# Two weight matrices loaded in column halves, and the first tile's last part taken in pairs of row blocks

### What does this kernel compute?

```python
xn = layernorm(x)
x  = x + attention(xn, q_w, k_w, v_w, o_w, o_b, unity_scale) + ffn(xn, W_r, W_k, W_v, mu_r, mu_k)

# ffn
x_prev = x shifted by one row, zeros in the first
xr = mu_r * x + (1 - mu_r) * x_prev
xk = mu_k * x + (1 - mu_k) * x_prev
r  = sigmoid(xr @ W_r.T)
k_act = square(relu(xk @ W_k.T))
out = r * (k_act @ W_v.T)
```

### Which lines change?

The two matrices of the last part are each loaded in two column halves, in the order wr_t first half, wv_t first half, wr_t second half, wv_t second half, each with a semaphore of its own. In tile 0 the last part goes in the order (block, half) = (0,0), (1,0), (0,1), (1,1), (2,0), (3,0), (2,1), (3,1); the other tiles keep (0,0), (0,1), (1,0), and so on. TensorE waits for each half where it first needs it. The store of a row block waits until both of its halves are done in the new order.

```diff
+    def gate_order(t):
+        if t == 0:
+            return [(f + g, half) for f in (0, 2) for half in range(2) for g in range(2)]
+        return [(f, half) for f in range(4) for half in range(2)]
+
+    def rows_gated(r):
+        t, f = divmod(r, 4)
+        return 8 * t + gate_order(t).index((f, 1)) + 1
...
-        for i, (dst, src) in enumerate(((wv, v_w), (wfk, wk_t), (wfr, wr_t), (wfv, wv_t))):
+        for i, (dst, src) in enumerate(((wv, v_w), (wfk, wk_t))):
             gp.dma_start(out=dst.rearrange("p (i m) -> p i m", i=8),
                          in_=src.rearrange("(i p) m -> p i m", p=128)).then_inc(w_ld[i], 16)
+        for half in range(2):
+            w = slice(512 * half, 512 * half + 512)
+            for dst, src, done in ((wfr, wr_t, wr_ld), (wfv, wv_t, wf_ld)):
+                gp.dma_start(out=dst.rearrange("p (i m) -> p i m", i=8)[:, :, w],
+                             in_=src.rearrange("(i p) m -> p i m", p=128)[:, :, w]).then_inc(done[half], 16)
...
-            gp.wait_ge(y_done, 2 * (r + 1))
+            gp.wait_ge(y_done, rows_gated(r))
...
-            if t == 0:
-                pe.wait_ge(w_ld[2], 16)
-                pe.wait_ge(w_ld[3], 16)
             pe.wait_ge(xr_done, 8 * (t + 1))
-            for f in range(4):
-                for half in range(2):
-                    n = 40 * t + 24 + 2 * (2 * f + half)
-                    w = slice(half * 512, (half + 1) * 512)
-                    group(n, ...).then_inc(r_ps, 1)
-                    if f == 0 and half == 0:
-                        pe.wait_ge(kact_done, 8 * (t + 1))
-                    group(n + 1, ...).then_inc(fv_ps, 1)
+            for j, (f, half) in enumerate(gate_order(t)):
+                n = 40 * t + 24 + 2 * j
+                w = slice(half * 512, (half + 1) * 512)
+                if t == 0 and f == 0:
+                    pe.wait_ge(wr_ld[half], 16)
+                group(n, ...).then_inc(r_ps, 1)
+                if t == 0 and f == 0:
+                    pe.wait_ge(wf_ld[half], 16)
+                if j == 0:
+                    pe.wait_ge(kact_done, 8 * (t + 1))
+                group(n + 1, ...).then_inc(fv_ps, 1)
```

More of the change, by code:

```diff
@@ L120, in build_nc @@
     wk_ld = [sem(f"wk_ld{i}") for i in range(2)]
-    w_ld = [sem(f"w_ld{i}") for i in range(4)]
+    w_ld = [sem(f"w_ld{i}") for i in range(2)]
+    wr_ld = [sem(f"wr_ld{i}") for i in range(2)]
+    wf_ld = [sem(f"wf_ld{i}") for i in range(2)]
     ones_set, us_exp, us_step, mu_done = sem("ones_set"), sem("us_exp"), sem("us_step"), sem("mu_done")
@@ L453, in vector_program @@
                     take_transposed(n1 + m - 1)
-            for f in range(4):
+            for j, (f, half) in enumerate(gate_order(t)):
                 r = 4 * t + f
-                for half in range(2):
[L457 to L466, removed]
+                n = 8 * t + j
+                xh = x2[r % 2][:, half * 512:(half + 1) * 512]
+                v.wait_ge(sig_done, n + 1)
+                v.wait_ge(fv_ps, n + 1)
+                v.tensor_mul(sig[n % 2], sig[n % 2],
+                             bank(group_bank(40 * t + 24 + 2 * j + 1))).then_inc(gate_done, 1)
+                v.wait_ge(gate_done, n + 1)
+                v.wait_ge(ob_added, r + 1)
+                v.tensor_tensor(xh, xh, sig[n % 2], ALU.add).then_inc(y_done, 1)
         def take_fill(n):
@@ L654, in tensor_program @@
                     transposes(n1 + m)
-            if t == 0:
-                pe.wait_ge(w_ld[2], 16)
-                pe.wait_ge(w_ld[3], 16)
             pe.wait_ge(xr_done, 8 * (t + 1))
-            for f in range(4):
-                for half in range(2):
-                    n = 40 * t + 24 + 2 * (2 * f + half)
-                    w = slice(half * 512, (half + 1) * 512)
-                    group(n, lambda i: xr[:, i * 512 + f * 128: i * 512 + (f + 1) * 128],
-                          lambda i: wfr[:, i * 1024:(i + 1) * 1024][:, w]).then_inc(r_ps, 1)
-                    if f == 0 and half == 0:
-                        pe.wait_ge(kact_done, 8 * (t + 1))
-                    group(n + 1, lambda i: kact[:, i * 512 + f * 128: i * 512 + (f + 1) * 128],
-                          lambda i: wfv[:, i * 1024:(i + 1) * 1024][:, w]).then_inc(fv_ps, 1)
+            for j, (f, half) in enumerate(gate_order(t)):
+                n = 40 * t + 24 + 2 * j
+                w = slice(half * 512, (half + 1) * 512)
+                if t == 0 and f == 0:
+                    pe.wait_ge(wr_ld[half], 16)
+                group(n, lambda i: xr[:, i * 512 + f * 128: i * 512 + (f + 1) * 128],
+                      lambda i: wfr[:, i * 1024:(i + 1) * 1024][:, w]).then_inc(r_ps, 1)
+                if t == 0 and f == 0:
+                    pe.wait_ge(wf_ld[half], 16)
+                if j == 0:
+                    pe.wait_ge(kact_done, 8 * (t + 1))
+                group(n + 1, lambda i: kact[:, i * 512 + f * 128: i * 512 + (f + 1) * 128],
+                      lambda i: wfv[:, i * 1024:(i + 1) * 1024][:, w]).then_inc(fv_ps, 1)
         def fill(n):
```

### What did one profiled run look like?

The page is one execution under the profiler, slowest core; times in us unless marked ns, Lnnn a source line. Parts: engine busy times, 40 slices in busy tenths (PEclk is TensorE's granted clock), DMA queues, the critical chain, the costliest instruction groups (busy, mean ns, idle before and its releaser), DMA issues.

```text
span 1399.6 us, 20687 instructions; the slowest of 8 cores (1393.5 to 1399.6 us)
## 1 busy us (share of the span) xinstructions
PE 1302.8 (93%) x6912; PEld 523.5 (37%) x6912; DVE 641.5 (46%) x965; ACT 878.5 (63%) x1168; POOL 127.7 (9%) x112
## 2 busy tenths in 40 slices
PE   2569999999999999996999999999999999999995
PEld 1234444444444444442333333333333333333332
DVE  6522838383838383442334444333344444333432
ACT  1222424242424242421999999999999999999991
POOL 3101111111212021121000000000000000000000
PEclk9889999999999999998999999999999999999998
DMA  8993424242525152653505014140141421402111
GB/s 193 187 172 105 163 87 181 84 184 78 189 73 195 59 209 78 145 184 113 106 1 153 31 56 128 61 152 31 46 138 46 126 73 46 137 31 91 61 46 75
DMA packets 58396, 151.09 MB, mean 108 GB/s; under 512 B 4420, under 2 KB 22852, under 8 KB 56248
## 3 DMA queue, kind: packets, MB, share of 16 engines
q1 hardware_dynamic: 40760, 101.53, 22.8%
q0 software_dynamic: 17536, 48.24, 13.2%
HBM read 106.76 MB, written 57.67 MB: 117 GB/s over the span
## 4 chain that ended last, share of the span: by engine, by line
PE 81%; ACT 7%; DMA 6%; issue 2%; another core or an unknown queue 1%; DVE 1%; POOL 1%; SPq 0%; ACTq 0%; DVEq 0%; POOLq 0%
PE ps L618 37%; PE ps L731 16%; PE ps L723 10%; PE ps L692 7%; PE ps L679 7%; ACT W L598 6%; DMA W<-v_w 3%; PE ps L745 1%; DMA B<-x 1%; PE ps L716 1%; PE ps L609 1%; DMA y_scr<-B 1%; ACT W L595 1%; DMA B<-xnT_scr 0%
## 5 line engine op out<-in xcount | busy, mean ns | idle before, releaser
L598 ACT ACTIVATE W<-ps 128x1024 bf16<-128x1024 f32 x512 | 501.8, 1025 | 15.4 <-PE ps L723 7.4
L618 PE MATMUL ps<-W,B 128*128 128x512 bf16 x1536 | 339.9, 383 | 29.4 <-DMA W<-v_w 14.1
L731 PE MATMUL ps<-W,vs 128*128 128x512 bf16 x1024 | 309.9, 384 | 1.5 <-ACT W L598 1.5
L618 PE MATMUL ps<-B,W 128*128 128x512 bf16 x1024 | 228.0, 381 | 5.4 <-DMA W<-k_w 5.4
L618 PEld LDWEIGHTS ps<-W,B 128*128 128x128 bf16 x1536 | 150.6, 98 | 213.3 <-issue 38.4
L484 DVE COPY W<-ps 128x512 f32<-128x512 f32 x64 | 44.3, 692 | 381.9 <-PE ps L731 381.9
L679 PE MATMUL ps<-B,W 128*128 128x512 bf16 x512 | 151.7, 389 | 9.6 <-DVE B L472 6.3
L692 PE MATMUL ps<-W 128*128 128x512 bf16 x512 | 151.2, 386 | 5.3 <-DVE W L492 5.3
L618 PEld LDWEIGHTS ps<-B,W 128*128 128x128 bf16 x1024 | 100.0, 98 | 124.6 <-issue 8.6
L574 ACT ACTIVATE B<-ps 128x512 f32<-128x512 f32 x64 | 38.2, 597 | 155.1 <-PE ps L618 143.6
L731 PEld LDWEIGHTS ps<-W,vs 128*128 128x128 bf16 x1024 | 63.6, 98 | 114.5 <-issue 93.5
(11 more groups left out here) (65 smaller groups left out, 998.6 us busy)
## 6 DMA issues: line engine op xcount, KB each, us to landing
B<-x SPq DMA_DIRECT2D x64, 512.0 KB, 6.2
y_scr<-B POOLq DMA_DIRECT2D x32, 512.0 KB, 3.4
B<-y_scr SPq DMA_DIRECT2D x32, 512.0 KB, 13.4
out<-B POOLq DMA_DIRECT2D x32, 512.0 KB, 2.9
B<-v_scr SPq DMA_DIRECT2D x30, 324.0 KB
v_scr<-B SPq DMA_DIRECT2D x24, 384.0 KB, 2.3
xnT_scr<-B SPq DMA_DIRECT2D x8, 1024.0 KB, 11.1
B<-xnT_scr SPq DMA_DIRECT2D x8, 1024.0 KB, 4.8
```

Of the source, the lines that this page charges most:

```text
L598: a.activation(pbuf[g % 4], src, AF.Exp).then_inc(e_done, 1)
L618: inst = pe.matmul(bank(group_bank(n)), weights(i), moving(i), start=(i == 0), stop=(i == 7))
L731: inst = pe.matmul(bank(4 + h), vs[:, g * 1536 + pr * 192 + 64 * h: g * 1536 + pr * 192 + 64 * h + 128], pbuf[g % 4][:, h * 512:(h + 1) * ...
```

### What were the times without the change?

| | |
|---|---|
| time, median of 3 runs | 1398.49 us (1397.3 to 1399.1) |
| the profiled execution's own time | 1401.15 us |
| its span, slowest core (core 1) | 1399.6 us |
| spans of all cores | 1393.5 to 1399.6 us |
| mean granted TensorE clock, by core | 0.979 to 0.983 |
| TensorE busy | 1302.8 us (93%) |
| ScalarE busy | 878.5 us (63%) |
| VectorE busy | 641.5 us (46%) |
| GpSimd busy | 127.7 us (9%) |
| moved by DMA | 151.09 MB |

### Faster or slower?

Change in run time: -0.51%.

The changed kernel took 1391.81 us (median of 6 runs), the kernel before beside it 1398.8 us; the ratio is 0.9949 with a 95% interval of 0.9935 to 0.9963. By the ratio that is 7.1 us less, by the medians 7.0. In a second sample it took 1390.95 us beside 1398.41, with the same ratio and interval. Medians are over all runs; the ratios leave disturbed executions out.

A forecast was written before the change was run, and what follows sets the result against it. Where the change acts, the weight load was taken as the bound. Five groups done in the idle time, less packet cost and a 1.3 us wait, leave 7.7 us, say 7.3 kept: 1391.2 us, range 1388.6 to 1395.2.

The forecast's parts named there:

- main step: Tile 0, last part: TensorE does five of sixteen groups, 1.75 us each, in its 13.0 us idle time before the value weights land.
- the packets: Weight loads of tile 0: 1 KB packets take 5% more per byte, so the last half lands at 107.9 us.
- the clock: Tile 0, after about 4.5 us idle: a lowered TensorE clock costs little, at most 2 us.
- new wait: Tile 1, fourth key group: TensorE waits 1.3 us for the bank of VectorE's seventh product; a 2 us clock cost falls into it.
- The first halves are in time: Tile 0, last part: first column halves land at 85.6 and 92.6 us, before TensorE needs them from 93.8.
- the sum: From the idle time to tile 1's fourth key group: reached at 134.0 us instead of 141.7, leaving 7.7 us.
- Later stages keep most of it: After tile 1's fourth key group: TensorE stays the bound, and some 7.3 of the 7.7 us are kept.
- The way to a slower time: Tile 0 loads: packets cost 0.16 us or more, last half some 12 us late, about 1402 us; chance of slower 0.05.

### Why was the prediction right, and which terms were off?

The prediction said 1391.2 us with a range of 1388.6 to 1395.2; 1391.81 and 1390.95 us were measured. Its main step held. Two of its terms, the packets and the clock, were off and cancelled each other.

**What sets the time.** The main cause is that in the first tile TensorE no longer stands still until both last weight matrices have landed. Before, it idled 12.1 to 14.8 us there on the eight cores; after, it does five of sixteen matmul groups in that time and idles 3.2 to 4.7 us at the last half, and up to 1.4 us more at the half before. The stretch from the end of the feed-forward key groups to tile 1 fell from 43.32 to 34.55 us, by 8.77 us, and five groups of 1.75 us are 8.75. That it is the work done ahead, and not the way the matrices are loaded, was shown by loading in halves and waiting for all of them first: 1398.03 us, ratio 1.0005, with the pause back at 11.7 to 14.0 us. With the halves waited for one by one and the old order of row blocks, three groups went ahead, and the kernel took 1391.32 us. The two groups more that the new order of row blocks puts ahead show in the traces (2.2 to 2.3 us, its new wait included), but not in the times, which overlap.

**The first halves are in time.** Right: on seven cores the four groups on the first halves ran without a wait, and on one the second of them began 0.38 us late; the receptance group of the second half waited 0 to 1.4 us.

**Smaller packets cost 1.4 us at the last landing.** This step failed. It took the time that a packet holds an engine as its price. In the kernel before, at 78 to 94 us, the weight queue's 1,022 packets carried 2.06 MB and took 86.6% of 16 engines' time. The same line of the changed kernel, core 3:

```profile
q0 software_dynamic: 2041, 2.06, 96.2%
```

Twice the packets, a share 11% larger, and the same 2.06 MB in the same 16 us. So the time that a packet holds an engine is not its price here. The shares of the two busy queues together are above 100% (86.6 and 19.5% in that stretch before), which suggests that the packets wait on each other and that their times hold this waiting. The last piece landed 44.3 to 45.3 us after the attention's value weights (v_w) on the mean core in the six executions with halves (45.2 in both of the changed kernel), and 45.2 and 44.5 us in the two with whole matrices. The Trainium skill, page "DMA: Bandwidth & Descriptors", section "Why small descriptors are slow (HBM only)", puts a fixed overhead of about 3 cycles on each packet, which for 1 KB instead of 2 KB would be an estimated 4 to 5%. These landings show none of it.

**The clock costs little, at most 2 us.** This step was sized too low: the sum has it at nothing. It rested on one pause of 3.05 us on one core, after which 32 matmuls still took 7.07 us. On four of the eight cores of the same trace they took 8.5 to 8.75 us behind pauses of 2.3 to 3.9 us. Core 4 of the kernel before, with its first 4 us behind the pause in the second row (us; busy time and instructions of TensorE, weight loads, VectorE, ScalarE, GpSimd; granted clock, DMA share, GB/s):

```profile
39.31 8.75 PE L618 MATMUL ps<-B,W 128*128 128x512 bf16 x32 [3.86 <-DMA W<-k_w]
39.30:43.30 4.00, 3.99 (x12) 1.55 (x13) 1.83 (x3) 0.98 (x2) 0.00 (x0) 0.62 0.98 162
```

In the changed kernel, after pauses of 3.7 to 4.5 us on cores 0, 3 and 5, the mean granted clock of the next 2 to 4 us was 0.50 or 0.57 (0.50 is the lower of the two levels, 1.2 GHz, and 1.00 the upper, 2.4 GHz), and on all eight cores the 88 matmuls behind the pause took 20.5 to 22.0 us. With TensorE kept busy through the pause they took 19.15, at a granted clock of 1.00, and the kernel took 1386.75 us instead of 1389.23 (with ratios whose intervals overlap). So the lower clock cost 1.3 to 2.8 us of the stretch. It is not new. In the kernel before, core 1, the first row here is the stretch behind its pause of 13.0 us, and the second the same 128 matmuls in tile 1, at full clock, where they had taken 29.89 us in tile 0:

```profile
107.00:111.00 4.00, 4.00 (x11) 1.33 (x10) 0.00 (x0) 0.58 (x1) 0.00 (x0) 0.50 0.00 0
179.72 27.79 PE L618 MATMUL ps<-W,B 128*128 128x512 bf16 x128
```

On the mean core the 128 lost 2.3 us to it before, and the 88 lose 2.1 after. That is why the stretch fell by just five groups, and why the sum was too hopeful: it set 88 matmuls at full clock against 128 that held the loss, and so counted this loss as won. When the changed kernel was run a second time, pauses of 3.15 and 1.95 us on two cores left the 88 at 19.15 us, while one of 3.17 us in the first run did not, so the length of the pause alone does not decide it. The Trainium skill, page "TensorE: Matmul & The Clock Gate", section "What's actually happening", says that the lower clock is the default and that activity lifts it. The run with extra matmuls agrees, with 19.15 us at a granted clock of 1.00.

**The new wait costs 1.3 us, and the clock's loss falls into it.** The first half of this was right in its mechanism. With the new order of row blocks alone and the matrices loaded whole, tile 1's keys stopped up to 2.91 us for a bank behind VectorE's seventh product, and the kernel took 1399.89 us, 1.9 more than before. In the changed kernel the two steps from a store to the next row's sum took 9.3 and 10.6 us where 10.2 each were counted. The wait was 0 to 0.9 us in one execution and 0 to 2.4 us in the other; on the mean core tile 1 up to its first receptance group was 0.6 and 1.2 us longer. Storing row 1 ahead of row 2's bias took the wait away on all cores, 1389.23 us. The second half was wrong. By the prediction's own times only 1.3 of 2 us fit into the wait, and on five of the eight cores of the first execution there was no wait for that bank, so nothing hid the clock's loss there.

**The sum.** Predicted from the end of the feed-forward key groups (93.8) to tile 1's fourth key group (134.0): 40.2 us, against 47.9 before. Measured on the slowest core, 92.6 to 132.37: 39.7. The missing price of the packets (1.4 us less) and the clock (1.7 us more) cancelled, and the wait was 0.6 us there and not 1.3. That the total was better than its terms is luck. "Later stages keep most of it" held: 1217.6 us before and 1217.1 after from tile 1's last part to the end.

**The way to a slower time** needed halves that land some 12 us late. They did not land late at all.

### What carries over to other kernels?

Where an engine waits for the last of several loads, cut the loads along the loop that uses them and order the loop by what lands first; count the gain as the work that fits ahead of the last piece, here five groups of 1.75 us. Set a loss that both kernels have, as the lower clock after the pause here, on both sides of the sum. Then follow the new order through every buffer that it frees later: here a two-buffer chain of store, load and bias took back 0.6 to 1.2 us, and one exchange of two issues gave it back. Price a smaller transfer by bytes moved in a stretch, not by the time of one packet, when the engines' summed share is at or above one, as it was here.

### What was not expected of the hardware?

Sixteen matmuls whose result nobody reads shortened the mean core's stretch by 2.0 us (34.25 to 32.29), since they held the granted clock at 1.00 over a gap of 3.5 to 4.6 us. The medians were 2.5 us apart (1389.23 and 1386.75 us), with ratios whose intervals overlap.

Two more issues on GpSimd held up VectorE at the start. GpSimd and VectorE in the timeline of core 1 before:

```profile
17.84 0.90 POOL L306 DMA_DIRECT2D W<-wv_t  x1
18.24 6.61 DVE L370 TENSOR_SCALAR B<-B,lnsml 128x1024 bf16<-128x1024 f32 x2
18.71 3.56 POOL L308 MEMSET vs<- 128x4096 bf16 x1
22.15 1.43 POOL L309 MEMSET B<- 128x1536 bf16 x1
```

and of core 3 after:

```profile
16.60 8.35 DVE L389 TENSOR_SCALAR B<-B,lnsml 128x1024 bf16<-128x1024 f32 x2
17.06 0.91 POOL L325 DMA_DIRECT2D W<-wr_t  x1
17.93 0.92 POOL L325 DMA_DIRECT2D W<-wv_t  x1
18.79 3.58 POOL L327 MEMSET vs<- 128x4096 bf16 x1
22.24 1.45 POOL L328 MEMSET B<- 128x1536 bf16 x1
```

Two normalizing instructions, which take 0.81 us each elsewhere, last until GpSimd is through with its issues and memsets: 6.61 us before and 8.35 after, 1.7 us more, as the two added issues (0.91 and 0.92). With the matrices loaded whole again and only the new order of row blocks kept, so without the two issues, it was 6.6 us again on seven of eight cores, here core 1; in every run with halves it was 7.5 to 8.4 us:

```profile
16.34 6.61 DVE L382 TENSOR_SCALAR B<-B,lnsml 128x1024 bf16<-128x1024 f32 x2
```

In the changed kernel the next transposes wait for these instructions, 9.33 us instead of 7.6 on every core. The first key group began behind VectorE on all eight cores (1.65 us), where on seven it had begun behind the load. It seems to have cost little, because the second half of k_w, landing near 39 us, still sets the start of the fifth key group on six of the eight cores. The Trainium skill, page "SBUF — State Buffer", section "Who interferes with whom", says that GpSimd and a VectorE instruction in a two-port mode take turns on a shared pair of ports, and that the later one is blocked whole. The rows agree with that, as VectorE's instructions end 1.3 us after GpSimd's last memset in both kernels; that it is the ports that hold them is not shown by a run.
